# A language-model tower on eight cores: epsilon carried in the statistics, the first tile's copy ahead of the second tile, values in three groups, first maxima sent by ScalarE, and token-shift mixes read from the bank

## The chip, the cores and the metric

The kernel runs as one program on the 8 cores of one Trainium2 chip. The metric is the device time in microseconds of the slowest core. Each core computes 256 rows of the output; two cores share one of the four sequences.

## The reference

The part that matters, cut:

```python
h = one_hot(token_ids, 8000) @ e                       # (4, 512, 256); ids up to 31992, unknown ids give zero rows
# attention with 16 heads of 16 channels, on the layer-normed rows
x = layernorm(h)                                       # (x - mean) / sqrt(var + 1e-5)
q, k, v = x @ Wq.T, x @ Wk.T, x @ Wv.T
h = h + softmax(q k^T / sqrt(256)) v
# channel mix
x = layernorm(h)
x_prev = x shifted by one token, zeros in front
xr = mu_r * x + (1 - mu_r) * x_prev
xk = mu_k * x + (1 - mu_k) * x_prev
h = h + sigmoid(xr @ W_r.T) * (square(relu(xk @ W_k.T)) @ W_v.T)
```

All of it is fp32. A core holds all 512 tokens of its sequence for keys and values (4 tiles of 128 tokens; the first two are its own) and 256 queries.

## The kernel before, in words

Nothing is scheduled by a tool: each engine has its list of instructions, written out by hand, and waits on semaphores.

**Head.** GpSimd gathers the embedding rows of the four tiles (L333). VectorE takes a tile's statistics (`bn_stats` L600, `bn_aggr` L602), adds epsilon to the variance (`veps`, L604) and centres it (`xc`, L606); GpSimd raises `veps` to the power -0.5 (`rstd`, L340), ScalarE scales (`norm_scale`, `xn`, L452), TensorE transposes (`transpose_norm`, L841), ScalarE copies the transposed tile out (`xT_out`, `xnT`, L456), and TensorE projects it to queries and keys (`project`, L851), in five units: Q0 and Q1 are the queries of channels 0 to 127 and 128 to 255, K0A and K0B the keys of channels 0 to 127 in two halves of the tokens, K1 the other keys. TensorE is kept busy with multiplies of an identity before and between these (`keep_warm`, L831; `WARMING` of them ahead of the first tile).

**Parts and fills.** Queries and keys are split into up to three bf16 parts (ScalarE first part, VectorE second, GpSimd third) and DMA fills (`fill`, L254) stack the parts of one head under one another in `q_stack` and `k_stack`, so that one bf16 multiply gives an fp32-like product. SP issues most fills, GpSimd and ScalarE a few. `filled_max` and `filled_max_other` are the semaphores of the fills that the maxima need, `filled` and `filled_pool` those of the rest. The fills of channels 128 to 255 for `filled[1]` stand on SP behind a wait for the first group's transposed maxima.

**Maxima, then scores.** 32 times (8 groups of 4 heads) TensorE multiplies a head's scores into a bank (`scores_for_max`, L899; the first two through masked queries, L887) and VectorE reduces them to the negated row maximum (`maximum`, L630). GpSimd splits a group's four maxima into two bf16 parts (`split_max`, L365 and L367), TensorE transposes them (`shared("mT", G)`, L958), ScalarE copies them out (L484), and SP puts them into two rows of `q_stack` (`fill_maxima`, L262), where the transposed scores (`scores_transposed`, L920) subtract them. ScalarE exponentiates (L560), TensorE sums over the values (`weighted_sums`, L940). The eight value multiplies (`values`, L860) are put between the first maxima by `VALUES_AFTER`. In this text n2 is the third of these 32 score multiplies, and so on, and step 0 is the first transposed scores.

**Halo.** The row before the core's own first token is computed apart on 64 partitions (`halo_s`, L968; `halo_neg`, L682; and later pieces), as the shift by one token needs its normalised row.

**Tail.** The last sums (group 7) go through ScalarE's copy (`pvT`), a transpose (L962), denominators, weighting and residual on VectorE (L648, L654, L663). Tile 0 of the own rows is normalised again and transposed before that (L1000), tile 1 after it. The transposed rows are copied to `ynT` (ScalarE, for tile 1 also VectorE), with the halo's column in front. VectorE takes `dT`, the difference between a column and its own (L739), and from it `xkT` and `xrT` (L746). TensorE multiplies these with the weights (`key_mixing` L1007, `receptance` L1015), ScalarE takes relu and tanh, VectorE squares (L755), TensorE multiplies again (`value_mixing`, L1023), and VectorE gates and adds (L763, L769) for three pieces of output.

Of the kernel before, what the change touches and what calls it, by code (L numbers as in the profile page):

```python
# [24 lines left out]
P = 128  # L25
# [4 lines left out]
GH = 4  # L30
# [24 lines left out]
WARMING = 98  # L55
# [5 lines left out]
VALUES_AFTER = {(-1, 2): 2, (-1, 3): 1, (-1, 5): 1, (-1, 7): 2, (-1, 8): 2}  # L61
# [31 lines left out]
HALO_TASKS = [((-1, GH), "halo_s", 0), ((0, END), "halo_pT", 0), ((1, MIDDLE), "halo_sums", 0),  # L93
# [9 lines left out]
SHARED_AT = {at: [(kind, i) for a, kind, i in HALO_TASKS + SHARED if a == at] for at in PLACES}  # L103

def build(nc, ids, e, w, mu, consts_in, out):
    ctx = ExitStack()
    with ctx:
# [9 lines left out]
        def sems(name, n):  # L118
# [32 lines left out]
        stats2 = sb("stats2", [P, NQ, 2, 6])  # L151
        mean_var2 = sb("mean_var2", [P, NQ, 2])
        veps2, rstd2 = sb("veps2", [P, NQ]), sb("rstd2", [P, NQ])
        yc, yn, ynT = sb("yc", [P, NQ, C]), sb("yn", [P, NQ, C]), sb("ynT", [P, NC, TQ + 1])
        dT = sb("dT", [P, NC, TQ])
# [25 lines left out]
        yT_bank = (2 * (ps_mx[0],), (st_bank[0], st_bank[2]))  # L181
        fk_bank = ((ps_mx[1][:, 0:P], ps_pv[:, 0:P]), (st_bank[1][:, 0:P], ps_mx[0][:, 0:P]))
# [12 lines left out]
        ln1_stats, ln1_aggr, ln1_veps, ln1_rstd, ln1_centred, ln1_done = (  # L195
            sem(f"ln1_{n}") for n in ("stats", "aggr", "veps", "rstd", "centred", "done"))
# [22 lines left out]
        ln2_stats, ln2_aggr, ln2_veps, ln2_rstd, ln2_centred, ln2_done = (  # L219
            sem(f"ln2_{n}") for n in ("stats", "aggr", "veps", "rstd", "centred", "done"))  # L220
        yT_full, ynT_ready, d_ready = sem("yT_full"), sems("ynT_ready", NC), sem("d_ready")
# [44 lines left out]
        def _(sp):  # L266
            nc.sync.dma_start(id_i[:], ids).then_inc(ids_loaded, 16)
            for m in (WQ, WK):
                nc.sync.dma_start(wT[:, m], w[:, m]).then_inc(w_loaded[m], 16)
            sp.wait_ge(ones_ready, 1)  # L270
            nc.sync.dma_start(k_stack[KS:KS + NM, :, :], ones[:, :].unsqueeze(1).broadcast_to([NM, H, T])
                              ).then_inc(ones_filled, 16)
            nc.sync.dma_start(consts[:], consts_in).then_inc(consts_loaded, 16)

            sp.wait_ge(gathered[NT - 1], 16)
            nc.sync.dma_start(wT[:, WV], w[:, WV]).then_inc(w_loaded[WV], 16)
            nc.sync.dma_start(mu_c[:], mu).then_inc(mu_loaded, 16)
# [21 lines left out]
            sp.wait_ge(taken["mT"], 1)  # L299
            fill_maxima(nc.sync, 0)  # L300
# [21 lines left out]
        def _(pool):  # L322
# [58 lines left out]
            split_max(0)  # L381
# [782 lines left out]
```

## Time and profile before

| | us |
|---|---|
| median of 3 runs | 69.77 (69.53 to 70.84) |
| the profiled execution | 69.28 |
| its span on the slowest core (5) | 67.3 |
| spans of the eight cores | 66.8 to 67.3 |
| TensorE multiplies busy | 59.9 (89%) |
| VectorE busy | 46.5 (69%) |
| ScalarE busy | 34.3 (51%) |
| GpSimd busy | 30.5 (45%) |

The table's lower part is the page of the profile; a busy share is an average over stages with different limits. The span is counted from the first instruction to the last one of a core, and the execution's time has some 2 us more around it.

### The profile page before, as it was taken

The page shows a single profiled execution, that of the slowest core. Times are in us where ns is not written, and L with a number is a line of the kernel's source. Part 1 is how long each engine was busy: PE and PEld are TensorE (multiplying, and loading weights), DVE is VectorE, ACT ScalarE, POOL GpSimd, SP SyncE. Part 2 cuts the span into 40 slices and gives each one's busy share as a digit, 9 for nine tenths or more (in the row PEclk, how much of TensorE's full clock was granted, in tenths as well). Part 3 has the DMA queues.
Part 4 walks back from the last instruction along what each step waited for, and adds up shares of the span by engine and source line. Part 5 has one row for each costly group of instructions (what it writes and reads, how often), then busy time and mean ns, then how long its engine had stood idle before and what let it go on. Part 6 is the DMA issues. An engine that isn't in the chain of part 4 may idle for free.

```text
span 67.2 us, 1854 instructions; the slowest of 8 cores (66.8 to 67.3 us)
## 1 busy us (share of the span) xinstructions
PE 59.9 (89%) x710; PEld 44.1 (66%) x710; DVE 46.5 (69%) x118; ACT 34.3 (51%) x73; POOL 30.5 (45%) x63
## 2 busy tenths in 40 slices
PE   0899978999999999979999999999999997979930
PEld 0899956989963236555566666666678865858920
DVE  2290199439997696397785787877955858969760
ACT  0160146696364030696586897958778952330400
POOL 5388636428979960202020283838685364030000
PEclk9999999999999999999999999999999999999999
DMA  0688623204899995610441332200000000000022
GB/s 0 95 143 228 148 80 93 74 0 117 190 141 248 179 130 64 181 49 16 107 88 70 46 118 61 104 6 0 11 0 11 0 0 0 0 0 0 0 78 78
DMA packets 5194, 4.96 MB, mean 74 GB/s; under 512 B 978, under 2 KB 4210, under 8 KB 5186
## 3 DMA queue, kind: packets, MB, share of 16 engines
q1 hardware_dynamic: 4578, 3.81, 27.1%
q0 software_dynamic: 320, 0.85, 5.3%
q10 hardware_dynamic: 288, 0.20, 2.3%
q8 instruction: 5, 0.08, 0.5%
q14 instruction: 3, 0.02, 0.1%
HBM read 2.18 MB, written 0.26 MB: 36 GB/s over the span
## 4 chain that ended last, share of the span: by engine, by line
PE 61%; DVE 12%; issue 11%; POOL 4%; ACT 4%; DMA 2%; POOLq 1%; DVEq 0%; ACTq 0%
PE ps_st L920 11%; PE ps_mx L899 10%; PE ps_pv L940 7%; PE ps_st L860 5%; DVE neg_max L630 4%; ACT probs L560 3%; PE ps_st L851 3%; PE ps_mx L851 3%; DVE v_aug L595 3%; DMA id_i<-ids 2%; PE ps_st L841 2%; PE ps_mx L887 2%; PE ps_bg L962 2%; PE ps_bg L851 2%; POOL rden L410 2%
## 5 line engine op out<-in xcount | busy, mean ns | idle before, releaser
L630 DVE TENSOR_REDUCE neg_max<-ps_mx 128x1 f32<-128x512 f32 x32 | 20.8, 684 | 6.5 <-PE ps_mx L899 6.5
L560 ACT ACTIVATE probs<-ps_st 128x1024 f32<-128x1024 f32 x16 | 16.1, 1020 | 2.6 <-PE ps_st L920 2.1
L831 PE MATMUL ps_mx<-ident_b 128*128 128x128 bf16 x110 | 8.6, 253 | 2.4 <-POOL ident_b L327 1.9
L899 PE MATMUL ps_mx<-k_stack,q_stack 96*128 96x512 bf16 (+1 forms) x30 | 9.8, 382 | 0.6 <-DVE neg_max L630 0.4
L831 PEld LDWEIGHTS ps_mx<-ident_b 128*128 128x128 bf16 x110 | 8.2, 117 | 2.6 <-POOL ident_b L327 1.9
L920 PE MATMUL ps_st<-q_stack,k_stack 98*128 98x128 bf16 x128 | 9.6, 220 | 0.0
L920 PEld LDWEIGHTS ps_st<-q_stack,k_stack 98*128 98x128 bf16 x128 | 7.8, 99 | 1.8 <-issue 1.6
L365 POOL CAST m_part<-neg_max 128x4 bf16<-128x4 f32 x8 | 1.5, 186 | 14.6 <-DVE neg_max L630 14.6
L940 PE MATMUL ps_pv<-probs,v_aug 128*32 128x128 f32 x192 | 7.5, 278 | 0.1
L940 PEld LDWEIGHTS ps_pv<-probs,v_aug 128*32 128x32 f32 x192 | 4.6, 109 | 2.6 <-issue 2.0
L899 PEld LDWEIGHTS ps_mx<-k_stack,q_stack 96*128 96x128 bf16 (+1 forms) x30 | 2.8, 96 | 4.2 <-DVE neg_max L630 2.2
L333 POOL DMA_INDIRECT h_all<-e,id_c x4 | 4.1, 1023 | 2.1 <-DVE id_c L592 1.2
L860 PE MATMUL ps_st<-wT,xnT 128*128 128x256 f32 x16 | 4.7, 405 | 0.0
L484 ACT COPY mT<-ps_bg 8x128 bf16<-8x128 bf16 x7 | 1.7, 250 | 5.3 <-PE ps_bg L958 5.3
L410 POOL TENSOR_TENSOR rden<-sums,minus_one 128x4 f32<-128x4 f32 x4 | 4.1, 1021 | 0.6 <-ACT sums L487 0.6
L600 DVE BATCH_NORM_STATS2 stats<-h_all 128x6 f32<-128x256 f32 x4 | 1.7, 423 | 3.1 <-DMA h_all<-e,id_c 3.1
L340 POOL TENSOR_TENSOR rstd<-veps,half 128x1 f32<-128x1 f32 x4 | 2.5, 638 | 2.3 <-DVE veps L604 2.3
L860 PEld LDWEIGHTS ps_st<-wT,xnT 128*128 128x128 f32 x16 | 2.7, 189 | 1.2 <-issue 0.9
L422 POOL TENSOR_TENSOR rstd<-veps,half 128x1 f32<-128x1 f32 x2 | 1.2, 603 | 4.2 <-DVE veps L721 4.2
L616 DVE TENSOR_SCALAR q_masked<-q_part,consts 128x256 bf16<-128x256 bf16 x2 | 3.0, 1523 | 0.0
L962 PE MATMUL ps_bg<-ident,pvT 128*128 128x128 f32 x8 | 2.5, 316 | 0.5 <-ACT pvT L478 0.5
L452 ACT ACTIVATE xn<-xc,rstd 128x256 f32<-128x256 f32 x4 | 2.0, 509 | 1.7 <-POOL rstd L340 1.7
(147 smaller groups left out, 106.3 us busy)
## 6 DMA issues: line engine op xcount, KB each, us to landing
wT<-w SPq DMA_DIRECT2D x6, 256.0 KB, 2.7
k_stack<-k_part SPq DMA_DIRECT2D x9, 128.0 KB, 3.1
q_stack<-q_part SPq DMA_DIRECT2D x10, 64.0 KB, 3.0
k_stack<-k_part POOLq DMA_DIRECT2D x2, 128.0 KB, 3.4
k_stack<-k_part ACTq DMA_DIRECT2D x1, 128.0 KB, 5.6
q_stack<-mT SPq DMA_DIRECT2D x8, 2.0 KB
out<-y SPq DMA_DIRECT2D x1, 128.0 KB, 1.7
out<-y SPq DMA_DIRECT2D x2, 64.0 KB, 1.5
```

Of the source, the lines that this page charges most:

```text
L333: nc.gpsimd.indirect_dma_start(h_all[:, t, :], None, e, bass.IndirectOffsetOnAxis(ap=id_c[:, t:t + 1], axis=0)).then_inc(gathered[t], 16)
L410: nc.gpsimd.tensor_tensor(rden[:, G, :], heads[:, :, D], minus_one[:], ALU.pow).then_inc(rden_pool, 1)
L560: nc.scalar.activation(probs[:, first:first + PAIR].rearrange("p h t q -> p (h t q)"), ps_st[s % 2][:].rearrange("p h t q -> p (h t q)"), ...
L616: nc.vector.tensor_scalar(q_masked[:, h], q_part[:, 0, 0:2, 0:P], consts[:, MASK0 + h:MASK0 + h + 1], None, ALU.mult).then_inc(masked_read ...
L630: nc.vector.tensor_reduce(neg_max[:, n:n + 1], ps_mx[n % 2][:], AX.X, ALU.max, negate=True).then_inc(mx_reduced, 1)
L831: mm(bank[:, 0:P], ident_b[:], ident_b[:], start=True, stop=True)
L851: last = mm(unit_bank[u][:, tile * P - t0:(tile + 1) * P - t0 + extra], wT[:, m, k, c * P:(c + 1) * P], xnT[:, k, tile * P:(tile + 1) * P ...
L860: last = mm(v_bank[t // 2][:, (t % 2) * C:(t % 2 + 1) * C], xnT[:, c, own(t)], wT[:, WV, c, :], start=(c == 0), stop=(c == NC - 1))
L899: mm(ps_mx[n % 2][:], q_stack[0:rows, head, own(t)], k_stack[0:rows, head, :], start=True, stop=True).then_inc(mx_ready, 1)
L920: last = mm(ps_st[s % 2][:, i, kt, :], k_stack[0:KS + NM, g * GH + h, own(kt)], q_stack[0:KS + NM, g * GH + h, own(t)], start=True, stop=True)
L940: last = mm(pv_bank[G][h * VW:(h + 1) * VW, :], v_aug[:, kt, g * GH + h, :], probs[:, (G % 2) * GH + h, kt, :], start=(kt == 0), stop=(kt ...
L962: last = nc.tensor.transpose(ps_bg[:, 0:P], pvT[:, i % 2, :], ident[:])
```

## The change

- The second moment's epsilon is no longer added by an instruction of its own. `stats` and `stats2` get three more columns per tile, filled once at the start: a group with count 0, mean 0 and `EPS * C` as its third number, and `bn_aggr` takes it in with the others. GpSimd's power reads the variance itself.
- On SP the load of `consts` waits for the second gather, and the fill of the rows of ones stands behind the values' weights and `mu`.
- ScalarE scales tile 0 in two halves of 128 channels and copies it out before it scales tile 1; TensorE projects Q0 of tile 0 before it transposes tile 1. Tile 3 is scaled by VectorE. 92 warming multiplies instead of 98, and 6 instead of 12 behind the first transposes.
- The eight value multiplies stand in groups of 3, 3 and 2 (behind n1, n5 and n7).
- The first group's maxima are split by VectorE instead of GpSimd, and put into `q_stack` by a DMA that ScalarE issues. The wait for them on SP is gone, the four `filled[1]` fills behind it follow at once; the second group's fill stands behind the last two of these fills. The exponential of the halo is ahead of the copies of the values on ScalarE, and its transposes are ahead of n10 on TensorE.
- `ynT` and `dT` are gone. ScalarE copies the transposed rows out four times per tile, scaled by `1 - mu`, one column on (`as_previous`, into `prevT`), and VectorE adds `mu` times the bank's own columns to it (`mix`). GpSimd computes `1 - mu` and the halo's column of `prevT`. Tile 0's squares are on ScalarE. On VectorE tile 0's four mixes are together, ahead of the denominators of group 7. On TensorE the first half of tile 0's key mixing is ahead of the last transpose of sums, half of its value mixing ahead of tile 1's transposes, and 6 warming multiplies are left of 18.

The diff, cut to what the prediction speaks of:

```diff
-WARMING = 98
+WARMING = 92
-VALUES_AFTER = {(-1, 2): 2, (-1, 3): 1, (-1, 5): 1, (-1, 7): 2, (-1, 8): 2}
+VALUES_AFTER = {(-1, 2): 3, (-1, 6): 3, (-1, 8): 2}
...
-            sp.wait_ge(ones_ready, 1)
-            nc.sync.dma_start(k_stack[KS:KS + NM, :, :], ones[:, :].unsqueeze(1).broadcast_to([NM, H, T])
-                              ).then_inc(ones_filled, 16)
+            sp.wait_ge(gathered[1], 16)
             nc.sync.dma_start(consts[:], consts_in).then_inc(consts_loaded, 16)
...
-            sp.wait_ge(taken["mT"], 1)
-            fill_maxima(nc.sync, 0)
             fill(nc.sync, 1, True, 1, 3, filled[1])
             fill(nc.sync, 1, True, 0, 5, filled[1])
             fill(nc.sync, 1, False, 1, 3, filled[1])
             fill(nc.sync, 1, False, 0, 4, filled[1])
-            sp.wait_ge(taken["mT"], 2)
-            fill_maxima(nc.sync, 1)
             sp.wait_ge(part2_late, 2)
             fill(nc.sync, 1, False, 2, 5, filled[1])
             fill(nc.sync, 1, True, 2, 4, filled[1])
+            sp.wait_ge(taken["mT"], 2)
+            fill_maxima(nc.sync, 1)
...
-                pool.wait_ge(ln1_veps, t + 1)
-                nc.gpsimd.tensor_tensor(rstd[:, t:t + 1], veps[:, t:t + 1], half[:], ALU.pow).then_inc(ln1_rstd, 1)
+                pool.wait_ge(ln1_aggr, t + 1)
+                nc.gpsimd.tensor_tensor(rstd[:, t:t + 1], mean_var[:, t, 1:2], half[:], ALU.pow).then_inc(ln1_rstd, 1)
...
+            def as_previous(m, t, c):
+
+                act.wait_ge(yT_full, NC * t + c + 1)
+                if t == 0 and m == 1 and c == 0:
+                    act.wait_ge(mu_prev_ready, 1)
+                if t == 1 and m == 0:
+                    act.wait_ge(k_mixed, NC + c + 1)
+                nc.scalar.activation(prevT[:, m, c, 1 + t * P:1 + (t + 1) * P], yT_bank[t][c][:, c * P:(c + 1) * P],
+                                     ACT.Copy, scale=mu_prev[:, m, c:c + 1]).then_inc(prev_ready[m], 1)
...
-            norm_scale(0)
+            for c in range(NC):
+                norm_scale(0, slice(c * P, (c + 1) * P))
+            xT_out(0)
             norm_scale(1)
-            xT_out(0)
             xT_out(1)
             norm_scale(2)
-            norm_scale(3)
...
             shared("mT", 0)
+            act.wait_ge(taken["mT"], 1)
+            fill_maxima(nc.scalar, 0)
+            shared("halo_s", 0)
             v_out(0)
             v_out(1)
-            shared("halo_s", 0)
...
+            dve.wait_ge(ln1_centred, NT)
+            dve.wait_ge(ln1_rstd, NT)
+            nc.vector.tensor_scalar(xn[:, NT - 1, :], xc[:, NT - 1, :], rstd[:, NT - 1:NT], None, ALU.mult
+                                    ).then_inc(ln1_done_dve, 1)
...
+            def mix(m, t, c):
+
+                dst, done = ((xrT, r_mixed), (xkT, k_mixed))[m]
+                if t == 0 and m == 1 and c == 0:
+                    dve.wait_ge(prev_first, 1)
                     dve.wait_ge(mu_loaded, 16)
...
+                dve.wait_ge(prev_ready[0 if t == 0 else m], NC * t + c + 1)
+                nc.vector.scalar_tensor_tensor(dst[:, c, own(t)], yT_bank[t][c][:, c * P:(c + 1) * P],
+                                               mu_c[:, m, c:c + 1], prevT[:, m, c, own(t)], ALU.mult, ALU.add
+                                               ).then_inc(done, 1)
...
+            def split_first():
+                nm = neg_max[:, 0:GH]
+                dve.wait_ge(mx_reduced, GH)
+                nc.vector.tensor_copy(m_part[:, 0, 0, :], nm).then_inc(m_first, 1)
+                dve.wait_ge(m_first, 1)
+                nc.vector.tensor_tensor(m_part[:, 0, 1, :], nm, m_part[:, 0, 0, :], ALU.subtract).then_inc(m_split, 1)
+
             for n in range(AHEAD):
                 maximum(n)
                 if n == 0:
                     dve.wait_ge(halo_q_ready, 1)
                     second_part(Q1)
+                if n == GH - 1:
+                    split_first()
```

TensorE between the masked maxima and step 0. L860 (L893 in the changed kernel) is half of a value multiply, L899 (L932) a score multiply for a maximum, L968 (L1001) the halo's, L958 (L991) the transpose of the first group's maxima. Before:

```order
L860 MATMUL ps_st<-wT,xnT 128x256 [waits w_loaded2]
L860 MATMUL ps_st<-wT,xnT 128x256
L899 MATMUL ps_mx<-k_stack,q_stack 128x512 [waits filled_max_other0,filled_max0,mx_reduced]
L860 MATMUL ps_st<-wT,xnT 128x256
L899 MATMUL ps_mx<-k_stack,q_stack 128x512 [waits mx_reduced]
L968 MATMUL ps_pv<-k_full,halo_q_heads 32x512 [waits unit_out,halo_heads_ready]
L968 MATMUL ps_pv<-k_full,halo_q_heads 32x512
L899 MATMUL ps_mx<-k_stack,q_stack 128x512 [waits mx_reduced]
L860 MATMUL ps_st<-wT,xnT 128x256
L899 MATMUL ps_mx<-k_stack,q_stack 128x512 [waits mx_reduced]
L958 MATMUL ps_bg<-ident_b,m_part 8x128 [waits m_split,unit_out]
```

In the changed kernel:

```order
L893 MATMUL ps_st<-wT,xnT 128x256 [waits w_loaded2]
L893 MATMUL ps_st<-wT,xnT 128x256 x2
L932 MATMUL ps_mx<-k_stack,q_stack 128x512 [waits filled_max_other0,filled_max0,mx_reduced]
L932 MATMUL ps_mx<-k_stack,q_stack 128x512 [waits mx_reduced]
L1001 MATMUL ps_pv<-k_full,halo_q_heads 32x512 [waits unit_out,halo_heads_ready]
L1001 MATMUL ps_pv<-k_full,halo_q_heads 32x512
L932 MATMUL ps_mx<-k_stack,q_stack 128x512 [waits mx_reduced] x2
L991 MATMUL ps_bg<-ident_b,m_part 8x128 [waits m_split,unit_out]
L893 MATMUL ps_st<-wT,xnT 128x256 x3
```

The single values between n2 and n3 and between n4 and n5 are gone; n3 directly follows n2, n5 follows n4, and the first maxima's transpose has three values behind it.

VectorE in the tail, from the residual of group 6 to the scaling of tile 1. Before:

```order
L663 TENSOR_TENSOR h<-attn,h_known 128x64 [waits h_masked,oT_taken]
L739 TENSOR_TENSOR dT<-ynT 128x128 [waits ynT_ready0,mu_loaded,halo_col_taken]
L739 TENSOR_TENSOR dT<-ynT 128x128 [waits ynT_ready1]
L746 SCALAR_TENSOR_TENSOR xkT<-dT,mu_c,ynT 128x128 [waits d_ready] x2
L648 RECIPROCAL rden<-ps_bg 128x4 [waits oT_full]
L639 BN_STATS stats<-h 128x6 [waits h2_ready1]
L654 TENSOR_TENSOR attn<-ps_bg,rden 128x64 [waits rden_ready]
L746 SCALAR_TENSOR_TENSOR xrT<-dT,mu_c,ynT 128x128
```

In the changed kernel:

```order
L697 TENSOR_TENSOR h<-attn,h_known 128x64 [waits h_masked,oT_taken]
L769 SCALAR_TENSOR_TENSOR xkT<-ps_mx,mu_c,prevT 128x128 [waits prev_ready0,mu_loaded,prev_first]
L769 SCALAR_TENSOR_TENSOR xkT<-ps_mx,mu_c,prevT 128x128 [waits prev_ready0]
L769 SCALAR_TENSOR_TENSOR xrT<-ps_mx,mu_c,prevT 128x128 [waits prev_ready0] x2
L673 BN_STATS stats<-h 128x6 [waits h2_ready1]
L682 RECIPROCAL rden<-ps_bg 128x4 [waits oT_full]
L688 TENSOR_TENSOR attn<-ps_bg,rden 128x64 [waits rden_ready]
```

Both `xrT` mixes have moved ahead of the reciprocal of group 7, and the two `dT` differences are gone.

## Rows read from the trace of the kernel before

**Rows 1.** Stretches: us, length, busy by engine, granted clock, DMA share, GB/s

```profile
8.30:14.20 5.90, 4.41 (x49) 3.79 (x47) 4.07 (x16) 3.83 (x10) 2.59 (x5) 1.00 0.29 79
14.20:20.00 5.80, 5.80 (x47) 5.17 (x47) 5.30 (x8) 3.74 (x11) 4.80 (x6) 1.00 0.66 123
20.00:27.40 7.40, 7.14 (x27) 3.11 (x26) 5.68 (x11) 1.53 (x5) 4.54 (x8) 1.00 0.95 159
32.40:47.00 14.60, 14.53 (x230) 9.33 (x229) 10.96 (x19) 11.25 (x23) 6.13 (x17) 1.00 0.24 66
```

**Rows 2.** The chain that ended last, its head: start, us, what

```profile
3.44 4.80 DMA h_all<-e,id_c
...
14.18 1.37 PE ps_mx L851 x12
...
19.97 0.86 PE ps_st L860 x4
...
21.32 0.63 PE ps_st L860 x2
...
25.20 1.06 PE ps_st L860 x4
```

**Rows 3.** The gathers: issue to landing of the four

```profile
DMA to landing us min/median/max: 3.1/3.5/4.8
```

**Rows 4.** Timeline of the head: start, us, engine, what, idle before

```profile
8.80 0.18 DVE L602 BATCH_NORM_AGGREGATE mean_var<-stats 128x2 f32<-128x6 f32 x1
9.02 0.15 DVE L604 TENSOR_SCALAR veps<-mean_var 128x1 f32<-128x1 f32 x1
9.09 0.40 DVE L606 TENSOR_SCALAR xc<-h_all,mean_var,known 128x256 f32<-128x256 f32 x1
9.33 0.60 POOL L340 TENSOR_TENSOR rstd<-veps,half 128x1 f32<-128x1 f32 x1 [0.99 <-DVE veps L604]
...
13.18 0.51 ACT L452 ACTIVATE xn<-xc,rstd 128x256 f32<-128x256 f32 x1 [0.30 <-POOL rstd L340]
```

**Rows 5.** Timeline, bf16 work of VectorE beside GpSimd, and the last of ScalarE's fills

```profile
15.41 0.77 DVE L616 TENSOR_SCALAR q_masked<-q_part,consts 128x256 bf16<-128x256 bf16 x1
...
16.43 2.27 DVE L616 TENSOR_SCALAR q_masked<-q_part,consts 128x256 bf16<-128x256 bf16 x1
...
17.45 1.16 POOL L345 TENSOR_TENSOR k_rest<-k_full,k_part 128x512 f32<-128x512 f32 x1
...
21.18 0.62 ACTq L254 DMA_DIRECT2D k_stack<-k_part  x1
```

**Rows 6.** DMA issues: KB, median us from issue to landing

```profile
k_stack<-k_part ACTq DMA_DIRECT2D x1, 128.0 KB, 5.3
```

**Rows 7.** Timeline, wait for n10 and the tail

```profile
29.09 0.39 PE L899 MATMUL ps_mx<-k_stack,q_stack 96*128 96x512 bf16 x1 [0.42 <-DVE neg_max L630]
...
56.18 0.67 DVE L746 SCALAR_TENSOR_TENSOR xkT<-dT,mu_c,ynT 128x128 f32<-128x128 f32 x2
...
58.48 0.21 DVE L719 BATCH_NORM_AGGREGATE mean_var<-stats 128x2 f32<-128x12 f32 x1
...
60.06 0.44 PE L1000 MATMUL ps_st<-ident,yn 128*128 128x128 f32 x2 [0.40 <-DVE yn L729]
...
60.43 0.27 ACT L506 COPY ynT<-ps_st 128x128 f32<-128x128 f32 x1 [0.45 <-PE ps_st L1000]
...
61.15 0.61 DVE L746 SCALAR_TENSOR_TENSOR xkT<-dT,mu_c,ynT 128x128 f32<-128x128 f32 x2
...
61.65 0.67 PE L1007 MATMUL ps_st<-xkT,wT 128*128 128x128 f32 x4
...
64.19 0.29 DVE L763 SCALAR_TENSOR_TENSOR gated<-tanh,ps_st 128x128 f32<-128x128 f32 x1 [0.44 <-PE ps_st L1023]
```

**Rows 8.** Two stretches in which TensorE hardly works

```profile
9.00:10.60 1.60, 0.11 (x3) 0.02 (x1) 1.51 (x7) 0.68 (x2) 0.89 (x2) 1.00 0.33 82
...
65.50:67.30 1.80, 0.00 (x0) 0.00 (x0) 0.00 (x0) 0.00 (x0) 0.00 (x0) 0.81 0.24 73
```

More of the change, by code:

```diff
@@ L194, in build @@
         gathered = sems("gathered", NT)
-        ln1_stats, ln1_aggr, ln1_veps, ln1_rstd, ln1_centred, ln1_done = (
-            sem(f"ln1_{n}") for n in ("stats", "aggr", "veps", "rstd", "centred", "done"))
+        eps_placed, ln1_done_dve = sem("eps_placed"), sem("ln1_done_dve")
+        ln1_stats, ln1_aggr, ln1_rstd, ln1_centred, ln1_done = (
+            sem(f"ln1_{n}") for n in ("stats", "aggr", "rstd", "centred", "done"))
         xT_full, xnT_ready = sem("xT_full"), sem("xnT_ready")
@@ L218, in build @@
             sem("halo_yn_ready"))
-        ln2_stats, ln2_aggr, ln2_veps, ln2_rstd, ln2_centred, ln2_done = (
-            sem(f"ln2_{n}") for n in ("stats", "aggr", "veps", "rstd", "centred", "done"))
-        yT_full, ynT_ready, d_ready = sem("yT_full"), sems("ynT_ready", NC), sem("d_ready")
+        eps2_placed = sem("eps2_placed")
+        ln2_stats, ln2_aggr, ln2_rstd, ln2_centred, ln2_done = (
+            sem(f"ln2_{n}") for n in ("stats", "aggr", "rstd", "centred", "done"))
+        yT_full, prev_ready = sem("yT_full"), sems("prev_ready", 2)
+        mu_prev_ready, prev_first = sem("mu_prev_ready"), sem("prev_first")
         k_mixed, r_mixed = sem("k_mixed"), sem("r_mixed")
@@ L575, in _ @@
             for c in range(NC):
-                yT_out(0, c)
+                for m in (1, 0):
+                    as_previous(m, 0, c)
             act.wait_ge(pvT_ready, GROUPS - 1)
             sums_out(GROUPS - 1)
-            relu_of(0)
+            for c in range(NC):
+                act.wait_ge(fk_full, c + 1)
+                nc.scalar.activation(relu[:, c, own(0)], fk_bank[0][c], ACT.Relu).then_inc(relu_done, 1)
+                act.wait_ge(relu_done, c + 1)
+                nc.scalar.activation(kaT[:, c, own(0)], relu[:, c, own(0)], ACT.Square).then_inc(squared, 1)
             tanh_of(0)
-            yT_out(1, 0)
+            for m in (1, 0):
+                for c in range(NC):
+                    as_previous(m, 1, c)
             relu_of(1)
@@ L800, in _ @@
             residual(GROUPS - 2)
-            mix_k(0)
+            for m in (1, 0):
+                for c in range(NC):
+                    mix(m, 0, c)
+            statistics(1, 0)
             denominators(GROUPS - 1)
-            statistics(1, 0)
             weigh(GROUPS - 1)
-            mix_r(0, 0)
             residual(GROUPS - 1)
-            mix_r(0, 1)
             statistics(1, 1)
             norm2_centre(1)
-            square(0)
             norm2_scale(1)
-            yT_out(1, 1)
-            mix_k(1)
-            for c in range(NC):
-                mix_r(1, c)
+            for m in (1, 0):
+                for c in range(NC):
+                    mix(m, 1, c)
             gate(0)
@@ L1016, in receptance, with value_mixing @@
                 last.then_inc(fr_full, 1)
-            def value_mixing(n):
+            def value_mixing(n, channels=range(NC)):
                 t, cols, bank = fv_pieces[n]
                 pe.wait_ge(w_loaded[WO], 16)
-                for c in range(NC):
+                for c in channels:
                     pe.wait_ge(squared, NC * t + c + 1)
                     last = mm(bank, kaT[:, c, own(t)], wT[:, WO, c, cols], start=(c == 0), stop=(c == NC - 1))
-                last.then_inc(fv_full, 1)
+                if channels[-1] == NC - 1:
+                    last.then_inc(fv_full, 1)
             pe.wait_ge(ident_ready, 2)
```

108 lines of the change are left out of this document (54 added, 54 removed).

## Prediction

> **What bounds the kernel now.** I read the stretches first, then the chain of waits, then the timeline of the head and of the tail, then the DMA issues. From 14.2 us on TensorE hardly pauses: 5.80 of 5.80, 7.14 of 7.40 and 14.53 of 14.60 us [rows 1]. That is not TensorE at its peak, but a multiply that starts earlier lets the next start earlier, and the waits of the other engines in the middle cost nothing. So the time is an arrival (when TensorE can begin), a middle that only moves along, the overheads between the first maxima, and a tail in which TensorE, VectorE and ScalarE wait for one another. The change leaves the middle (32.4 to 47) alone and works on the other three.
>
> In the head the chain runs through the first gather, 4.80 us from its issue at 3.44 [rows 2]; the four gathers took 3.1 to 4.8, 3.5 in the median [rows 3]. In the tail it runs through tile 1's second norm: the last `bn_aggr` starts at 58.48, the transposes at 60.06 after 0.40 us of TensorE waiting, key mixing at 61.65 [rows 7].
>
> The profiled execution took 69.28 us (span 67.3 and 2.0 around it), the median of the runs shown is 69.77, 0.5 more. The sum below is made against 69.28; as the result will be a median, I add 0.2 of that half microsecond.
>
> **Head, arrival.** The first gather shares its time with the loads ahead of it, among them the ones (32 KB) and the constants (81.5 KB), which the change moves behind it. Nothing needs them early: masked queries start at 15.41 [rows 5], and the constants are now issued near 8.5. Ends: nothing, or down to the median gather, 4.8 - 3.5 = 1.3 us. The first gather competes with the weights too, and these stay, and tile 3's own gather caps what an earlier tile 0 is worth. I take 0.3.
>
> **Head, from the statistics to the projections.** `veps` goes. For tile 0 the power started 0.35 us after `bn_aggr` ended (8.98 to 9.33); it started 0.16 after `veps` ended [rows 4], so with its releaser one step earlier it gains 0.19. On VectorE `veps` held its successor by 0.07 (9.02 to 9.09) [rows 4], in four tiles 0.28, so the last power is ready 0.07 x 3 + 0.19, say 0.35, earlier. Tile 3's scaling ran on ScalarE from 13.18 for 0.51 [rows 4]; on VectorE, like `xc`, it takes 0.40. It could end near 13.2 instead of 13.69. TensorE then has to have done the projections of tile 0 and 1: with Q0 ahead of tile 1's transposes and tile 0 copied out at once I get 13.15 for the start of the transposes of tiles 2 and 3 and 13.8 for their end, against 14.18 [rows 2]. Gain 0.4. The last three projections took 1.37 without a gap and still do, as tile 3's copy comes out in time. Cost of the order: ScalarE scales tile 1 some 0.1 later, hidden by Q0 on TensorE. The four small memsets on VectorE lie in its wait for the ids; the three more columns of `bn_aggr` cost nothing that I can see (12 columns took 0.21, 6 columns 0.18) [rows 4, 7].
>
> **Values in three groups.** A first group of two values took 0.86, 0.43 a value; the single one 0.63 and a pair later 1.06 [rows 2]: a group between bf16 multiplies costs 0.2 above its values. Five groups become three: 0.4. Against that, in the same stretch TensorE meets the reductions sooner. VectorE does the halo's maximum, its bias and n4's maximum in a row there, and gets the two instructions of the first split, about 0.3 to 0.4 us with their waits if it takes what GpSimd's did. TensorE has n4, n5, a transpose and three values to do meanwhile, some 2.3 us, against 1.5 on VectorE plus 0.35. So the cover holds with little to spare; I take 0.3 for the stretch.
>
> **Step 0 and step 1.** n10 waited for the reduction of n8 (TensorE idle 0.42) [rows 7]; the halo's transposes now fill that gap, and the halo's exponential is done long before: 0.2. Step 0 must find its maxima filled. Before, SP did that; now ScalarE's own queue does, behind a fill issued at 21.18 [rows 5] that took 5.3 us to land [rows 6], so until 26.5, or 26.1 with the head moved. I put step 0 at 26.5 to 26.8 (27.43 less the gains): just in time. The four `filled[1]` fills come 2 us sooner and compete; nothing waits for them until n16. The second group's fill goes behind two fills on SP that by then have been issued: nothing.
>
> Head: 0.3 + 0.4 + 0.3 + 0.2 = 1.2, less 0.1 for what VectorE's split lets through: 1.1. Middle: 0.
>
> **Tail.** VectorE's list from group 6's residual (ends 55.74) to `bn_aggr` at 58.48 [rows 7] was two differences, four mixes, and the same small work as now, with 0.25 of waiting for the last transpose. Now four mixes from the bank: 0.34 each like the pair of 0.67 from SBUF, or 0.29 like `gated` from a bank [rows 7]. ScalarE's four copies start when tile 0 is transposed, at 0.22 pitch and 0.27 each, and the fourth ends near 56.0; the mixes run from 55.75 to 57.05, `bn_aggr` at 58.3. Gain 0.2. No `veps`: 0.1 more. So tile 1's transposes start 0.3 earlier. The halo's column is computed on GpSimd ahead of group 5's normalising, in its wait: nothing. Squares on ScalarE end by 58.2, ahead of the value multiply that needs them.
>
> After tile 1's transposes: before, 61.76 - 60.06 = 1.70 to both `xkT` (the pair from 61.15 took 0.61), and TensorE had value mixing and eight warming multiplies, 1.3, to do there. Now a copy (0.27) and a mix (0.3) per half with the transposes' 0.25 and the hand-overs: 1.05 to the first, 1.38 to the second, and TensorE has 0.55 to do. Key mixing's second multiply, at about 61.87 before, comes 1.38 after the transposes, so 0.6 is gained beside the 0.3. `xrT` comes later than `xkT` by two copies and two mixes, 0.7, and is hidden by the rest of key mixing (0.67); ScalarE's relu goes behind these copies, hidden by receptance. Tail: 0.9.
>
> Sum: 1.1 + 0.9 = 2.0; 69.28 - 2.0 + 0.2 = 67.5 us. A measurement of this kernel can tell about 2% from no change, 1.4 us.
>
> **Rivals.**
>
> First, the maxima's fill lands late. ScalarE's fill in front of it shares the DMA engines with four SP fills more (384 KB, 2.4 us at the 159 GB/s of this stretch, whose DMA share was 0.95 already) [rows 1]. If half of that falls on it, it lands at 27.3 or later and step 0 starts as late as before: the head gives 0.3, the time is 68.3. For it: the 0.95. Against: the bulk of the ScalarE fill went before these could start. 
> Second, VectorE's first split is held by GpSimd. The same masked query took 0.77 us and then 2.27, and the long one ended at 18.70, just as a GpSimd operation that started at 17.45 for 1.16 ended [rows 5]. GpSimd is in such a stretch (4.54 of 7.40 us) [rows 1] when the split runs. If the copy or the subtraction has to wait for one operation of 1.16, n4's and n5's maxima come 1.2 late, 0.2 of it covered: the head gives 0.1 to 0.4 and the time is 68.4. Against: four columns are little, and the reductions, which are the bulk, ran beside GpSimd at their usual length. The page "GPSIMD Engine Reference" of the Trainium skill, under "Key points", says that the two share their SBUF interfaces, with contention for VectorE instructions in a two-port mode or with two inputs in SBUF; by that rule both new instructions are exposed, and the trace agrees for the masked query.
>
> Third, the tail gives back less: a mix from the bank beside ScalarE's reads takes 0.5 instead of 0.3, and four of them stand ahead of the group 7 work, 0.8 later. The time is 68.3.
>
> Fourth, slower: the granted clock falls. It is 1.00 through the 1.6 us from 9.00 in which TensorE worked 0.11, but 0.81 in the last 1.8 us, when TensorE had been idle since 64.53 [rows 8]. There are fewer warming multiplies now. If the first transposes find the lower of the two levels, 1.2 instead of 2.4 GHz, each multiply costs twice: the multiplies between 10.6 and 14.2, 3.2 of the 4.41 us [rows 1], add 3.2, and the time is 67.5 + 3.2 = 70.7, more if it lasts. It decides from 2 us of work at the lower level on. Against: the gap stays near 1.5 us, as tile 0 comes earlier by about the six multiplies left out.
>
> Fifth, better: the first gather gains 1.0, all else as forecast: 66.7.
>
> **Chances.** Forecast (67.0 to 68.0) 0.48, late fill 0.15, held split 0.12, tail 0.10, clock 0.04, better 0.11. Faster by over 2% means below 68.4 on the median's scale and 67.9 on the profile's; all of forecast and better and a third of the three middle ones: 0.71. Within 2%: 0.25. Slower: 0.04. The range: 66.5 to 68.7, from the better case to past the three near 68.3.
>
> **What would show it.** Right: first gather landed before 8.0; the last three projections start near 13.5; the start of step 0 (first transposed scores) near 26.3; the middle 1.1 earlier with the same lengths; tile 1's transposes near 58.7, key mixing 1.1 us behind. Wrong: TensorE waiting at step 0 for a DMA or at n6 for a maximum; a split instruction over 0.5 us on VectorE; mixes over 0.4 us; a granted clock below 1.00 before 64 us.

## The result, and the profile after

The changed kernel takes 76.84 us (median; 76.72 to 77.58), the kernel before 69.65 beside it: a ratio of 1.106, interval 1.100 to 1.113. It is slower by 7.2 us; 2.3 us less than the 69.77 of before was forecast. Here and below, medians and ranges are over all executions; a ratio with an interval compares only those in which no core spent long at the lower clock, and where nearly all executions did, no ratio stands.

First the cores of the changed kernel, each with its span and mean granted clock:

```profile
core 1: 70.5 us, clock 0.952
...
core 5: 74.9 us, clock 0.886
...
core 7: 67.7 us, clock 1.000
```

All eight run the same program on the same amount of data, and their spans differ by 7 us, as the clock does. Before, all were between 66.8 and 67.3 us. So there are two things to find: what the clock fell for, and why even core 7, whose clock never fell, is not faster.

The next rows are core 5 of the changed kernel, TensorE's timeline around the first values and step 0 (start, us, engine, what, and the idle time before it). They answer to [rows 2] and to the first multiply of [rows 7].

```profile
13.15 1.74 PE L884 MATMUL ps_mx<-xnT,wT 128*128 128x128 f32 x12
...
19.14 1.46 PE L893 MATMUL ps_st<-wT,xnT 128*128 128x256 f32 x6
...
23.21 0.22 PE L991 MATMUL ps_bg<-ident_b,m_part 128*8 128x128 bf16 x1 [0.52 <-DVE m_part L798]
...
25.41 1.13 PE L893 MATMUL ps_st<-wT,xnT 128*128 128x256 f32 x4
28.87 1.01 PE L953 MATMUL ps_st<-q_stack,k_stack 98*128 98x128 bf16 x8 [2.33 <-DMA q_stack<-mT]
```

And the same multiplies on core 5 of the kernel before:

```profile
26.51 1.13 PE L860 MATMUL ps_st<-wT,xnT 128*128 128x256 f32 x4
27.48 0.61 PE L920 MATMUL ps_st<-q_stack,k_stack 98*128 98x128 bf16 x8
```

Up to the last values the change did what it says. They end at 26.54 (28.87 less the wait of 2.33), and before they ended at 27.48: 0.94 earlier. Then TensorE stands still for 2.33 us, until the maxima have been written into `q_stack` (2.05 to 2.60 us on the eight cores). The first scores start 1.39 us later than before, and last 1.01 us instead of 0.61. The chain of waits of the changed kernel names the transfer, with its start and duration:

```profile
22.49 0.59 DVE m_part L798
23.75 4.99 DMA q_stack<-mT
28.87 1.01 PE ps_st L953 x8
```

2 KB took 5.0 us. Before, SyncE issued them at 24.98 and step 0 started 2.50 us after that issue, as soon as TensorE was free. The stretches show what goes with the late landing and what follows from it (columns as in [rows 1]); first core 5 of the changed kernel:

```profile
25.00:26.00 1.00, 1.00 (x5) 0.64 (x5) 0.76 (x3) 1.00 (x3) 0.00 (x0) 1.00 1.25 133
26.00:27.00 1.00, 0.54 (x3) 0.13 (x1) 0.56 (x1) 0.53 (x2) 0.29 (x2) 1.00 1.06 151
27.00:28.00 1.00, 0.00 (x0) 0.00 (x0) 0.00 (x0) 0.16 (x1) 0.10 (x1) 1.00 1.21 230
28.00:32.00 4.00, 3.13 (x18) 1.81 (x19) 1.29 (x2) 1.66 (x3) 0.00 (x0) 0.52 0.23 48
32.00:40.00 8.00, 8.00 (x50) 4.29 (x49) 4.37 (x8) 2.67 (x4) 0.77 (x4) 0.50 0.11 34
40.00:50.00 10.00, 10.00 (x130) 6.12 (x127) 5.20 (x9) 5.93 (x12) 2.48 (x8) 0.74 0.13 34
50.00:60.00 10.00, 9.69 (x181) 6.75 (x181) 7.42 (x18) 7.66 (x12) 7.06 (x15) 1.00 0.07 25
```

and core 5 before:

```profile
25.00:26.00 1.00, 1.00 (x5) 0.68 (x4) 0.95 (x2) 0.43 (x1) 0.00 (x0) 1.00 0.96 108
26.00:27.00 1.00, 1.00 (x5) 0.56 (x4) 0.38 (x1) 0.00 (x0) 0.00 (x0) 1.00 0.10 23
```

Read the granted clock and the DMA share, the two columns ahead of the last. Before, the DMA engines had nearly run dry (0.10) in the microsecond before step 0; now they are full to 28. And the granted clock, 1.00 up to the wait, is 0.52 and 0.50 in the 12 us behind it, the lower of its two levels (1.2 of 2.4 GHz). In the page it is the row of fives:

```profile
PEclk9999999999999995555555559999999999999999
```

Core 7 had the same wait and kept its clock. Its step 0 starts 1.6 us later than on core 7 before (28.64 against 27.01), its span is 0.9 longer (67.7 against 66.8), and its middle is as busy as before [rows 1]:

```profile
28.64 0.61 PE L953 MATMUL ps_st<-q_stack,k_stack 98*128 98x128 bf16 x8 [2.33 <-DMA q_stack<-mT]
```

```profile
32.40:47.00 14.60, 14.53 (x230) 9.14 (x227) 11.12 (x20) 10.39 (x21) 5.83 (x17) 1.00 0.20 57
```

### The profile page after: what moved, and what is told of

The parts are those of the page before. It is cut to its first block, busy times and chain, and to the rows that moved or that the text cites. A ratio compares the mean times of both kernels' runs of the same rounds, so it can differ in the third digit from the quotient of the medians.

```text
span 74.9 us, 1815 instructions; the slowest of 8 cores (67.7 to 74.9 us)
## 1 busy us (share of the span) xinstructions
PE 65.8 (88%) x686; PEld 47.2 (63%) x686; DVE 46.3 (62%) x112; ACT 36.8 (49%) x80; POOL 30.1 (40%) x63
## 4 chain that ended last, share of the span: by engine, by line
PE 68%; DVE 7%; DMA 7%; issue 6%; ACT 4%; POOL 4%; POOLq 1%; DVEq 0%
PE ps_st L953 12%; PE ps_mx L932 11%; PE ps_mx L859 11%; PE ps_pv L973 7%; DMA q_stack<-mT 7%; DVE neg_max L664 3%; PE ps_mx L884 3%; ACT probs L578 3%; PE ps_st L884 3%; PE ps_pv L1011 2%; PE ps_bg L884 2%; PE ps_st L893 2%; PE ps_mx L920 2%; PE ps_bg L991 2%; PE ps_bg L995 2%
## 5 line engine op out<-in xcount | busy, mean ns | idle before, releaser
L953 PE MATMUL ps_st<-q_stack,k_stack 98*128 98x128 bf16 x128 | 11.7, 248 | 2.3 <-DMA q_stack<-mT 2.3
L953 PEld LDWEIGHTS ps_st<-q_stack,k_stack 98*128 98x128 bf16 x128 | 9.6, 113 | 4.8 <-issue 4.7
L932 PE MATMUL ps_mx<-k_stack,q_stack 96*128 96x512 bf16 (+1 forms) x30 | 12.1, 478 | 0.0
L973 PE MATMUL ps_pv<-probs,v_aug 128*32 128x128 f32 x192 | 8.5, 306 | 0.1
L973 PEld LDWEIGHTS ps_pv<-probs,v_aug 128*32 128x32 f32 x192 | 5.3, 121 | 3.8 <-issue 3.0
L932 PEld LDWEIGHTS ps_mx<-k_stack,q_stack 96*128 96x128 bf16 (+1 forms) x30 | 3.0, 110 | 3.3 <-DVE neg_max L664 1.8
L893 PE MATMUL ps_st<-wT,xnT 128*128 128x256 f32 x16 | 4.2, 392 | 0.0
L893 PEld LDWEIGHTS ps_st<-wT,xnT 128*128 128x128 f32 x16 | 2.9, 189 | 0.7 <-issue 0.2
L341 POOL TENSOR_TENSOR rstd<-mean_var,half 128x1 f32<-128x1 f32 x4 | 2.3, 564 | 1.2 <-DVE mean_var L634 1.2
L457 ACT ACTIVATE h_known<-h_all,known 128x256 f32<-128x256 f32 x2 | 1.0, 511 | 3.3 <-DMA h_all<-e,id_c 3.3
L422 POOL TENSOR_TENSOR rstd<-mean_var,half 128x1 f32<-128x1 f32 x2 | 1.1, 562 | 3.8 <-DVE mean_var L751 3.8
```

What stands on the lines that cost most here:

```text
L341: nc.gpsimd.tensor_tensor(rstd[:, t:t + 1], mean_var[:, t, 1:2], half[:], ALU.pow).then_inc(ln1_rstd, 1)
L893: last = mm(v_bank[t // 2][:, (t % 2) * C:(t % 2 + 1) * C], xnT[:, c, own(t)], wT[:, WV, c, :], start=(c == 0), stop=(c == NC - 1))
L932: mm(ps_mx[n % 2][:], q_stack[0:rows, head, own(t)], k_stack[0:rows, head, :], start=True, stop=True).then_inc(mx_ready, 1)
L953: last = mm(ps_st[s % 2][:, i, kt, :], k_stack[0:KS + NM, g * GH + h, own(kt)], q_stack[0:KS + NM, g * GH + h, own(t)], start=True, stop=True)
L973: last = mm(pv_bank[G][h * VW:(h + 1) * VW, :], v_aug[:, kt, g * GH + h, :], probs[:, (G % 2) * GH + h, kt, :], start=(kt == 0), stop=(kt ...
```

## The experiments

No run leaves out computation. Two add TensorE multiplies of the identity whose products nobody reads.

**The maxima issued by SyncE again** (e1), the first group's and the second group's where they stood before, all else of the change kept:

```
 SP:  fills of filled_max[1]
+     sp.wait_ge(taken["mT"], 1); fill_maxima(nc.sync, 0)
      four fills of filled[1]
+     sp.wait_ge(taken["mT"], 2); fill_maxima(nc.sync, 1)
ACT: -act.wait_ge(taken["mT"], 1); fill_maxima(nc.scalar, 0)
```

> The changed kernel with one part undone: SP issues the first group's maxima again, behind its wait and ahead of the four filled[1] fills, and the second group's stand where they stood before. Theory A (the first group's fill lands at 28.7, TensorE idles 2.3 us before step 0, and the granted clock falls behind that idle time): TensorE waits under 0.4 us at step 0, granted clock 1.00 on all cores, time 67.3 to 68.3. Theory B (the clock falls because of fewer warming multiplies or the pauses of the new head order, the late fill only adds 2 us): mean clock stays near 0.91, time 73 to 75.

71.01 us (69.61 to 74.51), ratio 1.0046 [0.998, 1.011]. Most of the loss is gone, but not the wait (1.0 to 1.4 us on the eight cores, where under 0.4 was expected), and in eight of ten executions one to three cores still had a mean clock of 0.975 or less. TensorE, core 5:

```profile
27.69 0.61 PE L953 MATMUL ps_st<-q_stack,k_stack 98*128 98x128 bf16 x8 [1.22 <-DMA q_stack<-mT]
```

The fill was issued at 23.68, 1.3 us earlier than before, and let step 0 start 0.2 us later than before (27.69 against 27.48). So the head's 0.9 us was lost again, although SyncE issued.

**ScalarE issues, SyncE's four fills behind it held** (e2), which gives the small fill the company it had before.

```
 SP:  fills of filled_max[1]
+     sp.wait_ge(taken["mT"], 1)
      four fills of filled[1]
      ... (the rest as in the changed kernel)
```

> The changed kernel, ScalarE still issues the first group's maxima, but SP waits for them to be transposed before it issues the four filled[1] fills. Theory Q (the small fill is late because SP's four fills, 384 KB, were issued ahead of it): it lands by 26.5, TensorE waits under 0.4 us at step 0, clock 1.00, time 67.3 to 68.3. Theory R (it is late because it stands on ScalarE's queue behind the 128 KB key fill): it still lands after 27, TensorE waits 1 us or more, and the clock falls on some cores, time 69 to 76.

75.24 us (74.8 to 75.8). The wait was 1.3 to 1.7 us and the clock fell on five cores. Holding these fills takes 0.6 to 1.0 us off the wait, no more.

**TensorE kept busy through the wait** (e3): `keep_warm(40, st_bank[1])` ahead of step 0 in the changed kernel.

> The changed kernel with 40 identity multiplies (2.2 us) on TensorE right ahead of step 0's wait, so that the same DMA wait is spent working. Theory A: the fill lands as late as in the changed kernel (near 28.7), but the clock stays at 1.00 on all cores, every core looks like core 7 of the changed kernel (span 67.7), time 69.5 to 70.3. Theory B: clock near 0.91 as before, time 75 to 77.

70.65 us, ratio 1.010 [1.007, 1.014], a little above the 70.3 expected; in the profiled execution clock 0.999 or 1.000 on all cores, spans 67.8 to 68.4. TensorE, core 5:

```profile
26.21 2.40 PE L859 MATMUL ps_st<-ident_b 128*128 128x128 bf16 x40
28.70 0.61 PE L953 MATMUL ps_st<-q_stack,k_stack 98*128 98x128 bf16 x8
```

Step 0 is as late as in the changed kernel, and 6.2 us are back (6.5 if each kernel is taken against the kernel before measured beside it). So these are the clock's, and it falls when TensorE stands idle, not when step 0 is late. The head's fewer warming multiplies are not the reason either: they are as few here. The page "TensorE: Matmul & The Clock Gate" of the Trainium skill says under "Part 1: The HAM clock gate": "the default state is throttled, and activity releases the throttle." The trace agrees on core 5 (1.00 up to the wait, 0.52 behind it); core 7 kept 1.00 through the same wait.

**The kernel before, with this one part of the change** (e4): the first maxima issued by ScalarE, the second behind SyncE's fills.

> The kernel before with this one part of the change alone: ScalarE issues the first group's maxima, SP's four filled[1] fills follow at once, the second group's fill goes behind the last two. Theory A: the fill lands 4 to 5 us after its issue, near 29.5, TensorE idles near 2 us at step 0, the clock falls on most cores, time 75 to 78. Rival (the loss needs the earlier head of the whole change): wait under 0.6 us, time 69.5 to 70.5.

77.69 us (76.2 to 79.3). Step 0 waits 1.3 to 1.7 us, on core 5:

```profile
28.41 0.61 PE L920 MATMUL ps_st<-q_stack,k_stack 98*128 98x128 bf16 x8 [1.48 <-DMA q_stack<-mT]
```

and that core's clock is 0.908. This part alone is enough for the whole loss (7.7 us over the 69.98 beside it).

**GpSimd as the issuer** (e5), to learn whether ScalarE's queue is the slow one.

```
POOL: behind the third part of Q1 +pool.wait_ge(taken["mT"], 1); fill_maxima(nc.gpsimd, 0)
ACT:  -act.wait_ge(taken["mT"], 1); fill_maxima(nc.scalar, 0)
```

> The changed kernel, but the first group's maxima are issued by GpSimd, behind its third part of Q1, instead of by ScalarE; SP's fills follow at once as in the change. Theory D (the small fill waits its turn among the transfers that SP and ScalarE have issued, its own queue being empty from 25 us on; GpSimd's queue is served apart from these): it lands within 3 us of its issue, TensorE waits under 0.5 us at step 0, granted clock 1.00, time 68.5 to 69.5. Theory L (all 16 DMA engines are full until 28 and every transfer of that time lands then): it lands near 28, wait 1.2 us or more, the clock falls on some cores, 71 to 77.

77.18 us (76.9 to 78.3), the same landing from the third queue (chain, core 5):

```profile
24.09 4.95 DMA q_stack<-mT
```

So it isn't that ScalarE's queue is slow: another queue meets the same full engines.

**e1 with the four fills held longer** (e6), behind the second group's maxima:

> Kernel e1_sp_maxima, with the four filled[1] fills moved behind the second group's maxima on SP (nothing needs them before n16). In e1 the first group's fill landed 4.0 us after its issue at 23.7, at 27.7, where the kernel before needed at most 2.4 us and step 0 began at 27.4. Theory F (the fills issued right behind it share the engines with it): it now lands by 26.8, TensorE waits under 0.3 us, clock 1.00, time 68.3 to 69.2. Theory O (the fills issued before it hold it): still near 27.5, wait 0.9 to 1.2, time as e1, 69.6 to 71.

73.45 us (73.2 to 74.8), slower than either theory said. The wait was 0.8 to 1.1 us, against 1.0 to 1.4 in e1, so the fills *behind* the maxima were not its main cause; and held so long they are missed later (n16 waits 1.7 us for `k_stack<-k_part` on core 1). That left what stands *ahead* of the maxima.

**e1 kept busy** (e7), with 20 identity multiplies ahead of step 0.

> Kernel e1_sp_maxima with 20 identity multiplies (1.1 us) on TensorE ahead of step 0's wait. If the 1.0 to 1.3 us of idle time there is what makes the clock fall on one core or another in e1 (its runs differ from 69.6 to 74.5): granted clock 1.00 on all cores in all runs, spread under 1 us, time 69.0 to 69.7, as the spans of e1's undisturbed cores are 0.3 under those of before. If something else does it: the same spread as e1.

69.45 us (69.1 to 71.0), ratio 0.997 [0.993, 1.002]. Two of eleven executions here have a core at a clock of 0.975, against eight of ten with such a core or a slower one in e1: not the 1.00 everywhere that was expected, but nearly. So a wait of 1.0 to 1.4 us costs e1 clock too, on single cores and in some executions only; without that, e1 equals the kernel before.

**The tail alone** (e8): mixes taken from the bank, in the kernel before; the head and both statistics as before.

> The kernel before with the tail's part of the change alone: scaled copies instead of plain ones, mixes from the bank, tile 0's squares on ScalarE, the new order of VectorE and TensorE in the tail and 6 warming multiplies instead of 18 there; veps stays. In e1 the tail (from the last exponentials to the last output) came out 0.5 us shorter, of which veps is some 0.15. Expected: time 69.3 to 69.5, ratio 0.992 to 0.997, clock 1.00. If the forecast's 0.9 less veps holds: ratio 0.989.

69.0 us (68.76 to 69.51), ratio 0.994 [0.991, 0.998]: 0.4 us (0.1 to 0.7 by the interval); the forecast's 0.9 less `veps` would have been 0.989.

**The maxima ahead of channel 1's q fills** (e9), on e1. When the maxima are issued, SyncE has four fills of channel 1 in its queue. The DMA issues of the kernel before between 21 and 22.9 us, core 5 (KB, median us to landing), show how long the last two take:

```profile
q_stack<-q_part SPq DMA_DIRECT2D x2, 64.0 KB, 5.1
```

Issued up to 22.2, they land at about 27, just ahead of step 0. In e1 they are issued 0.7 earlier (20.94 and 21.57 on core 5), take 5.9, and land no earlier. The maxima stand behind them.

```
+           sp.wait_ge(taken["mT"], 1)
+           fill_maxima(nc.sync, 0)
            sp.wait_ge(part1_ready, Q1 + 1)
            fill(nc.sync, 1, False, 0, 0, filled_max[1])
            fill(nc.sync, 1, False, 1, 2, filled_max[1])
-           sp.wait_ge(taken["mT"], 1)
-           fill_maxima(nc.sync, 0)
```

> The kernel with SyncE issuing the first maxima fill (e1_sp_maxima), and now this 2 KB fill ahead of the two q fills of channel 1 (64 KB each, counted by filled_max[1]) instead of behind them. Theory L2 (on its queue the fill lands right behind the fills issued ahead of it, whose backlog ends at 26.8 to 27.4 us whenever the head is done): with only channel 1's k fills ahead, which landed at 25.4, the maxima land at 25.5 to 26.3, step 0 starts at 26.6 to 26.9 when the values are done, with no wait for q_stack<-mT, the clock stays at 1.00, and the kernel takes 68.3 to 68.9 us, faster than before. Rival R (a fill of 2 KB takes 3.5 us or more from its issue while the 16 engines are full, wherever it stands): step 0 at 27.5 to 27.8 as in e1_sp_maxima, wait 1.0 us or more, 70 to 71 us. Rival C1 (channel 1's q fills then land so late that its maxima wait): a wait of 0.5 us or more at the masked maxima behind step 0, 69.5 us or more.

**68.14 us** (67.91 to 69.05), ratio 0.976 [0.974, 0.979], the best of the series. No wait for `q_stack<-mT` on six cores, 0.26 and 0.28 us on cores 6 and 4; clock 0.996 or more on every core of the profiled execution. TensorE, core 1:

```profile
25.10 1.13 PE L893 MATMUL ps_st<-wT,xnT 128*128 128x256 f32 x4
26.14 0.61 PE L953 MATMUL ps_st<-q_stack,k_stack 98*128 98x128 bf16 x8
28.42 0.91 PE L932 MATMUL ps_mx<-k_stack,q_stack 96*128 96x512 bf16 x2
```

The third row is n11 and n12. n12 is the first that needs the q fills put behind, and it does not wait for them: issued at 24.15 and 24.75 on core 1, 3 us later than before, they took 2.3 us and were there at 27.0, only 0.2 later than before.

**The changed kernel with the same fills held** (e10): only `sp.wait_ge(taken["mT"], 1)` ahead of the same two fills, which holds the four `filled[1]` fills behind them too; ScalarE still issues the maxima.

> The changed kernel (ScalarE issues the first maxima fill), with SyncE's two q fills of channel 1 and all behind them held until mT is written, so that they are issued at about the same time as the maxima and not 2.5 us ahead. Theory L2 (what stands ahead of the small fill in the 16 engines sets its landing): it lands at 25.5 to 26.5, no wait of step 0 over 0.3 us, 68.3 to 69.3 us. Rival Q (ScalarE's own queue is served late, whatever SyncE has queued): landing at 28 us or later, wait of 1.5 us or more, the clock falls, 74 to 77 us.

68.67 us, ratio 0.985 [0.982, 0.987], chain of core 5:

```profile
23.62 3.33 DMA q_stack<-mT
...
27.08 0.61 PE ps_st L954 x8
```

One wait on SyncE takes 8.2 us off the changed kernel. The wait of step 0 was 0.5 to 0.9 us, above the 0.3 I had put down. ScalarE's own 128 KB fill is not the reason: it landed at 26.3 on core 5 (issued at 20.45, 5.8 us), the maxima only at 26.95, just behind SyncE's first q fill (issued at 23.68, 3.1 us).

**The same order in the kernel before** (e11):

> The kernel before with the same reordering alone: the maxima fill ahead of channel 1's two q fills. The fill lands at 26 to 26.5 instead of 26.9, but TensorE is busy with values until 27.0 there, so step 0 starts at 27.0 to 27.1 as before: ratio to before 0.995 to 1.005 by theory L2. If it is slower than 1.01, holding channel 1's q fills costs something of its own (rival C1).

70.02 us, ratio 1.003 [0.999, 1.006]. There TensorE has values to do until step 0, so an earlier landing buys nothing; it pays only once the head comes ahead.

## Why the prediction was wrong, step by step

**The step that failed** is "Step 0 must find its maxima filled" with "I put step 0 at 26.5 to 26.8 (27.43 less the gains): just in time". The start I gave for step 0 was right: TensorE was free at 26.54. The landing was not. I priced the small fill by one transfer, the 128 KB ahead of it in ScalarE's queue. That one landed near 26.5 (issued at 20.58, 5.9 us), as forecast, and the 2 KB landed at 28.7. They shared the 16 engines with SyncE's two q fills of channel 1, still under way, and with its four `filled[1]` fills, which no wait for the maxima held back any longer. e10, which postpones all six of these and leaves ScalarE's queue as it is, brings the landing from 5.0 us after the issue to 3.3; with only the four held it is 4.2 (e2, core 5); and e5 finds the same 5.0 on another queue.

The rival had this: "the maxima's fill lands late", at 27.3 or more. Two things were mis-sized. The fill came 1.4 us later than that, and the rival's price was a head that gives less, 68.3 us, as if TensorE's waiting cost only its length. Without the clock's part the late fill ended at 70.65 (e3), against my 68.3: that includes the 2.3 us which step 0 waited. With it I cited the rule of the page "DMA: Bandwidth & Descriptors" of the Trainium skill, "Queues, rings and completion order", that each DMA engine takes turns between the queues that have work; from it I read that the small fill "does not stand behind SP's". What the runs show goes against that reading: with SyncE's six fills postponed, in e10, it lands 1.7 us sooner.

**The clock.** My fourth rival had the right mechanism (a TensorE with little to do, then multiplies at twice their cost) and the wrong place: the first transposes, where the head's multiplies start. There the clock held. It fell at the wait that my first rival described. I had kept the two apart, and they are one case; [rows 8] had shown the clock at 0.81 behind an idle TensorE. Of the 7.2 us lost, 6.2 to 6.5 are the clock's (e3), and the other 0.7 to 1.0 is what the wait leaves once head and tail have given theirs.

**Head, arrival**: right in kind, too small. Issue to landing of the four gathers, core 5 after:

```profile
DMA to landing us min/median/max: 3.0/3.3/3.6
```

None takes the 4.8 of [rows 3], and the first lands 1.2 us earlier, not 0.3. That is the premise of my fifth rival, but not its time: VectorE takes the four tiles about 1.0 us apart, so tile 3 is not ahead by all of it. The aggregate of tile 0 in VectorE's timeline shows it:

```profile
7.50 0.20 DVE L634 BATCH_NORM_AGGREGATE mean_var<-stats 128x2 f32<-128x9 f32 x1
```

against 8.80 [rows 4]. Tile 3's, on which the last projections rest, starts at 10.95 instead of 11.99.

**Statistics to projections**: the row of the last three projections starts at 13.15 and ends at 14.89; before it ended at 15.55. So 0.66 of head here, where 0.7 with the arrival was forecast: right in the number, by two misses that cancel. The arrival gave more, and tile 3's aggregate is 1.04 ahead. But the row starts 0.86 ahead (14.01 before) and lasts 1.74 instead of 1.54. The step "as tile 3's copy comes out in time" failed: the copies of tiles 2 and 3 end at 13.50 and 14.05, and the projections that read them start 0.15 behind each.

**Values in three groups**: 0.66 became 0.94 at the last values, 0.3 as forecast. But my second rival is in it: VectorE's subtraction of the split took 0.58 us, against 0.20 for GpSimd's before, and ended at 23.07, just as an operation of GpSimd's that started at 22.38 for 0.67 ended; TensorE waited 0.52 for it at 23.21. The group overhead was worth more than I took and the cover less.

**Step 0 and step 1**: n10's wait for the reduction [rows 7] is gone in e9: its multiply starts at 28.58 on core 5, right behind the halo's transposes. Step 0 of e9 starts 0.3 to 0.9 us earlier than before core by core, 0.7 in the mean. With the tail's 0.4 and n10's 0.2 that is 1.3, and the spans are shorter by 1.4 in the mean (65.6 against 67.0).

**"Nothing waits for them until n16"**, of the four `filled[1]` fills, was true and missed the point: it was asked who waits for them, and not whose landing they put off.

**Tail**: 0.4 (e8) instead of 0.9. In e9, core 5, tile 1's last steps:

```profile
58.89 0.44 PE L1033 MATMUL ps_st<-ident,yn 128*128 128x128 f32 x2 [0.44 <-DVE yn L759]
...
60.16 0.68 PE L1040 MATMUL ps_st<-xkT,wT 128*128 128x128 f32 x4 [0.28 <-DVE xkT L769]
...
60.51 0.61 DVE L769 SCALAR_TENSOR_TENSOR xrT<-ps_st,mu_c,prevT 128x128 f32<-128x128 f32 x2 [0.24 <-ACT prevT L524]
...
61.27 1.10 PE L1048 MATMUL ps_st<-wT,xrT 128*128 128x256 f32 x4
...
62.92 0.29 DVE L784 SCALAR_TENSOR_TENSOR gated<-tanh,ps_st 128x128 f32<-128x128 f32 x1 [0.66 <-PE ps_st L1056]
```

The mixes cost what was forecast (0.61 for two). From the transposes to key mixing it is 1.27 instead of 1.59 [rows 7]: 0.3 gained, where I had 1.1 in place of 1.59. From there to `gated` it is 2.76 instead of 2.54: 0.2 given back. The step "`xrT` ... is hidden by the rest of key mixing" failed. ScalarE's copies of a half cost 0.32 each and not 0.22 to 0.27, `xrT` ends at 61.12, and receptance starts at 61.27, 1.11 behind key mixing instead of the 0.96 of before; the distance of 0.15 is what a hand-over from VectorE takes here. So behind the transposes 0.1 is left of 0.6. The part ahead of them was right: on core 5 of e8 they start at 59.72 instead of 60.06, 0.34 for the 0.2 forecast without `veps`.

**The total** that was forecast was a gain of 2.0 us; e9, with the maxima ahead of the fills that held them, gives 1.7.

**Where the small fill lands.** A full DMA share is not the whole of it. In e6, core 1, step 0 waited until 28.28, though the engines moved nothing any more from 27 us on (the last two columns):

```profile
26.00:27.00 1.00, 1.00 (x6) 0.69 (x5) 0.89 (x2) 0.00 (x0) 0.00 (x0) 1.00 0.51 50
27.00:28.00 1.00, 0.38 (x2) 0.00 (x0) 0.40 (x1) 0.59 (x1) 0.38 (x2) 1.00 0.00 0
```

The last q fill ahead of the maxima was issued at 22.41 there and took 5.6 us, so it landed at 28.0; the maxima were issued at 24.58 and landed 3.56 later, at 28.14. On core 5 it is 26.9 (21.18 and 5.7 us) and 27.02. So a landing comes a microsecond and more after the last packet here, and the small fill lands right behind the fills ahead of it. In the changed kernel, too, it lands 0.1 us behind one of SyncE's q fills (23.47 and 5.2 us, core 5), though that one stands on another queue.

**Open.** Why a landing comes so long after its packets, no run tells; nor why one core keeps its clock through a wait of 2.33 us and another doesn't. A version in which ScalarE's copies for `xrT` don't wait for `xkT` to be mixed wasn't tried.

## What to carry to other kernels

A small transfer on which the busiest engine waits is priced by all that the DMA engines have before them when it is issued, on whatever queue, and not by the one fill ahead of it: look at the DMA share up to the time at which it must have landed, and at when the fills issued ahead of it land. Moving work ahead doesn't move that backlog; put the small transfer in front of large ones that are needed later, and look at what a removed wait had held back. And a wait of TensorE in the middle of its work isn't priced by its length alone (here 2.3 us of waiting cost 6 more): join it with the clock, in one rival.

## What the runs showed of the hardware that was not expected

- With the 16 engines full, 2 KB took 5.0 us from ScalarE's queue, 4.95 from GpSimd's, 3.9 from SyncE's (e1), and 3.3 from ScalarE's with all six of SyncE's fills (512 KB) postponed (core 5).
- Two SyncE fills of 64 KB landed no earlier (about 27 us) though they were issued 0.7 us earlier in e1 (5.9 instead of 5.1 us), and at most 0.6 us later than before when they were issued 3 us later in e9 (2.3 us).
- The same idle wait took the clock down on some cores and not on others: 2.33 us on cores 5 and 7, mean clock 0.886 and 1.000. After waits of 1.0 to 1.4 us in e1 it was 0.975 or less on one to three cores in eight of ten executions, and above 0.99 on the others.
- ScalarE spent 1.06 us on issuing the 2 KB fill, where it spent 0.60 on its 128 KB fill at 20.58:

```profile
20.58 0.60 ACTq L257 DMA_DIRECT2D k_stack<-k_part  x1
23.46 0.26 ACT L496 COPY mT<-ps_bg 8x128 bf16<-8x128 bf16 x1 [2.90 <-PE ps_bg L991]
23.75 1.06 ACTq L265 DMA_DIRECT2D q_stack<-mT  x1
```

- A subtraction of 128 x 4 elements on VectorE took 0.58 us beside GpSimd's work:

```profile
22.49 0.58 DVE L798 TENSOR_TENSOR m_part<-neg_max,m_part 128x4 bf16<-128x4 f32 x1
```
